# The engines' hardware loops written out as straight code in a layer-norm, attention and FWHT-FFN kernel

**Profile.** The page is one execution under the profiler, slowest core; times in us unless marked ns, Lnnn a source line. Parts: engine busy times, 40 slices in busy tenths (PEclk is TensorE's granted clock), DMA queues, the critical chain, the costliest instruction groups (busy, mean ns, idle before and its releaser), DMA issues.

```text
span 1112.3 us, 19968 instructions
## 1 busy us (share of the span) xinstructions
PE 988.1 (89%) x6132; PEld 455.0 (41%) x6132; DVE 876.9 (79%) x1156; ACT 648.5 (58%) x1244; POOL 91.3 (8%) x157
## 2 busy tenths in 40 slices
PE   3789999999999689999989989988989998999983
PEld 2677987987987312222222222222222222222211
DVE  5958568568566699999989988989988998999911
ACT  2223123123124058877867877877777786787781
POOL 4501011011010000000000000000000001001000
PEclk9899999999999769999999999999999999999997
DMA  5010010010001101211211211101112212121101
GB/s 172 20 48 25 24 47 23 24 47 27 21 28 40 54 25 32 58 45 28 59 35 37 57 32 35 51 24 53 33 37 56 67 40 56 51 57 38 49 22 48
DMA packets 52204, 47.94 MB, mean 43 GB/s; under 512 B 21168, under 2 KB 37808, under 8 KB 52144
## 3 DMA queue, kind: packets, MB, share of 16 engines
q1 hardware_dynamic: 47280, 45.46, 14.3%
q10 hardware_dynamic: 4864, 1.84, 0.7%
HBM read 31.78 MB, written 11.01 MB: 38 GB/s over the span
## 4 chain that ended last, share of the span: by engine, by line
PE 59%; DVE 16%; ACT 13%; issue 8%; ACTq 2%; DMA 1%; DVEq 0%; SPq 0%; POOLq 0%
PE ps L947 20%; PE ps L1093 19%; PE ps L1079 13%; ACT work L684 10%; DVE negmax L886 8%; PE ps L1055 3%; DVE hid_p L790 3%; PE ps L1049 2%; DVE work L784 1%; ACT osum L672 1%; ACT work L631 1%; DVE xn L711 1%; ACTq L597 1%; PE ps L999 1%; DVE nsin_sb L779 1%
## 5 line engine op out<-in xcount | busy, mean ns | idle before, releaser
L684 ACT ACTIVATE work<-ps 128x512 f32<-128x512 f32 x1024 | 534.4, 604 | 183.0 <-PE ps L1079 169.4
L886 DVE TENSOR_REDUCE negmax<-ps 128x2 f32<-128x1024 f32 x512 | 600.6, 1217 | 43.8 <-PE ps L1049 32.1
L1079 PE MATMUL ps<-q,k 50*128 50x512 f16 x1024 | 313.2, 389 | 35.3 <-ACT work L684 15.9
L1049 PE MATMUL ps<-k,w2h 48*128 48x512 f16 x1024 | 269.5, 398 | 14.1 <-DVE negmax L886 13.0
L1093 PE MATMUL ps<-work,v 128*32 128x512 f32 x2048 | 277.6, 614 | 2.4
L1079 PEld LDWEIGHTS ps<-q,k 50*128 50x128 f16 x1024 | 79.0, 95 | 378.7 <-ACT work L684 341.1
L947 PE MATMUL ps<-xnt_p,w_p 128*128 128x512 f32 x768 | 190.6, 401 | 11.4 <-DVE w_p L855 7.0
L631 ACT ACTIVATE work<-ps 128x512 f32<-128x512 f32 x64 | 38.3, 598 | 230.0 <-PE ps L947 139.9
L947 PEld LDWEIGHTS ps<-xnt_p,w_p 128*128 128x128 f32 x768 | 142.7, 190 | 45.1 <-DVE w_p L855 7.3
L947 PE MATMUL ps<-w2t_p,hid_p 128*128 128x256 f32 x768 | 90.6, 279 | 2.2 <-DVE hid_p L790 2.0
L947 PEld LDWEIGHTS ps<-w2t_p,hid_p 128*128 128x128 f32 x768 | 89.0, 188 | 4.3 <-DVE hid_p L790 4.3
(11 more groups left out here) (72 smaller groups left out, 409.4 us busy)
## 6 DMA issues: line engine op xcount, KB each, us to landing
qk_parts<-qkp SPq DMA_DIRECT2D x16, 384.0 KB, 2.9
w2h<-qk_parts SPq DMA_DIRECT2D x96, 64.0 KB, 2.5
k<-qk_parts SPq DMA_DIRECT2D x192, 32.0 KB, 1.8
q<-qk_parts SPq DMA_DIRECT2D x96, 64.0 KB, 2.3
x_in<-in_x SPq DMA_DIRECT2D x8, 512.0 KB, 3.3
x_in<-osum SPq DMA_DIRECT2D x128, 32.0 KB, 1.9
xn<-recip_rows SPq DMA_DIRECT2D x32, 128.0 KB
out<-y SPq DMA_DIRECT2D x3, 1024.0 KB, 5.6
```

The source lines that it names most:

```text
L684: nc.scalar.activation(prob[j % 2][:, h, :], ps[:, 4 + u % 3, :], ACT.Exp, scale=scale_reg).then_inc(exp_done, 1)
L886: nc.vector.tensor_reduce(negmax[m % 2][:, half, :, j, t % (ST // QB)], two, AX.X, ALU.max, negate=True).then_inc(ring_free, 1)
L1049: m = pe.matmul(two[:, e, :], q1[p][rows, j, t * P:(t + 1) * P], k1[p][rows, half * 512:(half + 1) * 512], start=True, stop=True)
L1079: pe.matmul(ps[:, 4 + u % 3, :], k2[p][rows, kt * P:(kt + 1) * P], q2[p][rows, h // 2, half * 512:(half + 1) * 512], start=True, stop=True ...
```

**Old kernel.**

| what | value |
|---|---|
| median time of 3 runs | 1113.12 us (1112.04 to 1113.93) |
| profiled execution | 1114.09 us, its span 1112.3 us |
| mean granted clock of TensorE | 0.965 of full |
| busy: PE / VectorE / ScalarE / GpSimd | 89% / 79% / 58% / 8% of the span |
| chain that ended last: PE / VectorE / ScalarE / issue | 59% / 16% / 13% / 8% |
| instruction fetch queues | q8 19 packets, 0.31 MB; q14 41 packets, 0.34 MB |

**Computes.**

```python
xn = _layernorm(x)
out = x + attn(xn) + ffn(xn)

# attn: 16 query heads of 16, 2 key/value groups
q = (xn @ wq + bq).reshape(b, s, 16, 16); k, v = ... .reshape(b, s, 2, 16)
q = (q * cos + rotate_half(q) * sin) * hd ** (-0.5)
k = k * cos + rotate_half(k) * sin
scores = einsum('bqhd,bkhd->bhqk', q, repeat(k, 8)) * hd ** (-0.5)
attn = softmax(scores)
out = einsum('bhqk,bkhd->bqhd', attn, repeat(v, 8)).reshape(b, s, d) @ wo + bo

# ffn: D 256, H 1024
hidden = fwht(silu(xn @ W1.T) * (xn @ W3.T))
out = hidden @ W2.T
```

**Change tried.** Every `Fori` becomes a Python `for`, so that all blocks and all iterations are written out one behind the other in each engine's program. i is then a constant: wait values and addresses are constants too, and there is no branch back. The instructions that work on data, and their order on each engine, are the same.

```diff
@@ block.sync
-            with sp.Fori(0, NBLK - 2) as i:
+            for i in range(0, NBLK - 2):
                 store_parts(i)
                 ...
-            with sp.Fori(1, NIT - 3) as i:
+            for i in range(1, NIT - 3):
                 refill(i, False, False, False)
-            with sp.Fori(NIT - 3, NIT - 1) as i:
+            for i in range(NIT - 3, NIT - 1):
                 refill(i, False, False, True)
@@ block.gpsimd
-            with pool.Fori(1, NBLK) as i:
+            for i in range(1, NBLK):
                 norm_scale(i)
                 residual(i)
...
-            with pool.Fori(1, NIT - 1) as i:
+            for i in range(1, NIT - 1):
                 iteration(i, False, False)
@@ block.scalar
-            with act.Fori(1, NBLK - 1) as i:
+            for i in range(1, NBLK - 1):
                 stage1(i, False, False)
...
-            with act.Fori(1, NIT - 1) as i:
+            for i in range(1, NIT - 1):
                 iteration(i, False, False)
@@ block.vector
-            with dve.Fori(1, NBLK - 1) as i:
+            for i in range(1, NBLK - 1):
                 stage1(i, False, False)
...
-            with dve.Fori(1, NIT - 1) as i:
+            for i in range(1, NIT - 1):
                 iteration(i, False, False)
@@ block.tensor
-            with pe.Fori(1, NBLK - 1) as i:
+            for i in range(1, NBLK - 1):
                 stage1(i, False, False)
...
-            with pe.Fori(1, NIT - 1) as i:
+            for i in range(1, NIT - 1):
                 iteration(i, False, False)
```

**Predicted.** Straight steps were taken as bound by TensorE without a gap. Returns 17.5 us, steps 12, iteration 1's projection about 1 and first-phase blocks 1.5 make 32 us: 1113 - 32 = 1081 us, range 1075 to 1088 us.

**Outcome.** New time over old: 0.9708, so faster.

The changed kernel took 1081.93 us (median of 4 runs, 1081.05 to 1083.06) against 1113.53 us for the kernel before beside it: a ratio of 0.9708, 95% interval 0.9672 to 0.9744.

A forecast was written before the change was run, and what follows sets the result against it.

The forecast's parts named there:

- The return: ScalarE's attention loop, iteration boundaries: return plus register-form opening steps cost 3.50 us, five times, 17.5 us.
- What lies in the return: Within the 3.50 us per boundary: 2.10 us is ScalarE alone, the rest address and wait arithmetic ahead of the projection.
- The step: Inside attention iterations: loop step 2.475 us, straight 2.42 or 2.39; 0.07 us over 28 steps, 2.0 us per iteration, 12 us.
- The projection's arithmetic in iteration 1: Attention iteration 1, with no return ahead of it: the output projection's arithmetic goes, about 1 us.
- The blocks of the first phase: First phase, bound by TensorE with little register work: 1.5 us gained, an estimate.
- The sum: Whole kernel: 17.5, 12 and about 1 us make 30.5 us; with 1.5 us for first-phase blocks, 32 us.
- The way to a slower kernel: Longer program stalls ScalarE at some twenty page ends, 42 us against 32 gained, 1123 us; slower given 0.03.

**Why the prediction was right, and where one of its steps missed.**

The main cause of the 3% is one loop on one engine: ScalarE's over the attention iterations. With that loop alone written out the kernel took 1086.99 us against 1116.70 us for the kernel before beside it, a ratio of 0.9738, where the whole change reached 0.9708; with everything straight and that loop alone put back it took 1107.87 us. It cost in two ways: its five returns, 14.9 us in all, and 2.10 us of longer steps in each of six iterations, 12.6 us. Iterations 1 to 6 fell by 30.3 us in all.

- **The return.** The prediction set 3.50 us for each of five returns together with the first register-form steps of the next iteration, from the difference between a looping boundary and a falling-through one. Right in size. With ScalarE returning once instead of five times, an iteration without a return took 85.66 us, the one boundary was 2.92 us longer than its neighbours, and the kernel ran at 0.9894 of before. In the kernel before, iterations 1 to 6 took 528.84 us, so its five returns cost 2.98 us each in the mean. Another 0.48 us is arithmetic in the five steps up to the output projection, read from iteration 1, which has no return ahead of it (15.51 us in the loop, 15.03 us straight). 5 x 2.98 = 14.9 us.
- **What lies in the return.** Here a step missed. The prediction took 2.1 us for ScalarE's stall and laid the rest, 1.4 us, on address and wait arithmetic ahead of the output projection. The arithmetic is 0.48 us. About 1.0 us of that rest is TensorE's clock: behind each return of the kernel before the granted clock dropped to the lower of its two levels, 0.66 of full over 5 us, and a pair of score matmuls took 0.43 us there instead of 0.22. The first two steps of an iteration behind a return take 6.05 us together, 5.02 without one. So the 3.50 us are about 2.0 us idle, 1.0 us slow clock and 0.5 us arithmetic, and the trace of the kernel before had shown all three. Two returns bear the clock's part out, because the clock stayed at full behind them: the two steps took 5.01 us with ScalarE's two waits before an exponential written in the other order (6.00 to 7.27 us behind the other four returns), and 5.32 us with everything straight but ScalarE's loop (6.03 to 6.29 us).
- **Why the return is dear on ScalarE.** In one iteration of the kernel before, the trace holds about 303 instructions of ScalarE, 172 of VectorE and about 1,270 of TensorE. All three return within half a microsecond of each other; TensorE and VectorE have their next instruction after 0.3 us and no fetch, ScalarE after 2.8 to 3.5 us with a fetch of 8,192 bytes in between. When VectorE's body was made three iterations long, its single return cost 3.19 us, with 2.38 us idle and a fetch. The Trainium skill, "Runtime: NRT & Kernel Launch", Instruction fetch mechanics, says that a taken branch to code outside the engine's window forces a fetch before execution goes on, and that TensorE's instruction memory is four times that of most engines. The trace agrees on the fetch: from the first return on, the queue that carries ScalarE's code moved 27 blocks in the kernel before and 8 with ScalarE's loop alone straight. It agrees with more room on TensorE, whose queue moved nothing from 559 to 1019 us while about 1,270 instructions went round. The 512 instructions that the page gives most engines are not the length of a body that returns free here: 303 on ScalarE were already too many, and the measurement decides.
- **The step.** The prediction took 0.07 us from each of 28 further steps, 2.0 us per iteration, for ScalarE's register work between exponentials. Right: an iteration without a return fell from 85.66 to 83.08 us, 2.58 us, which is the 0.48 us of the first five steps and 2.10 us of the other 27. It is sharper than register work at large: one operation, about 0.09 us with the time until the exponential starts, stood behind the score tile's arrival, on a cycle TensorE - ScalarE - TensorE of 2.47 us. Exchanging the two waits so that another operation came last gave 2.39 us, the pace of TensorE alone, with all the register work kept. Not all of the 2.58 us is ScalarE's: with its loop alone straight, an iteration still took 83.56 us, 0.48 us more than 83.08, and the chain went through register operations of VectorE at the output projections.
- **The projection's arithmetic in iteration 1**, about 1 us in the prediction, was set too large: its first five steps fell from 15.51 to 15.03 us.
- **The blocks of the first phase**, 1.5 us as an estimate: the first exponential of iteration 0 came at 397.14 us instead of 398.34 us. But over the five traces that keep the blocks' loops, it lay between 396.41 and 399.56 us, so this term is neither confirmed nor refuted, and that it fits the total may be luck.
- **The sum.** Forecast for the attention 30.5 us; iterations 1 to 6 fell from 528.84 to 498.50 us, 30.3 us. Forecast 1081 us, measured 1081.93 us. The terms add up as set, but the one that holds the return was explained in part by the wrong thing.
- **The way to a slower kernel**, stalls of ScalarE in the longer code that were to take it to 1123 us, did not come: the fetch queues carried 1.05 MB instead of 0.65 MB, and iterations 1 to 6 run at 83.1 us and the full granted clock.

What stays open: a kernel in which ScalarE's loop tells its sequencer ahead where the branch back goes was written, but there is no measurement of it. So that the fetch itself is the stall follows from the fetch in the trace and from the body's length, not from taking the fetch away. How long a body may be before its return gets dear was not measured between 172 and 303 instructions.

**What to carry to other kernels.**

If one iteration is already straight code, compare it step by step with the looped ones: the trace of the kernel before then holds the whole price of the loop. Unroll first the engine whose return shows idle time with "issue" as its end, and look for half a clock behind it; the length of the body alone does not tell, as TensorE's, the longest here, returned in 0.3 us. Several iterations per trip buy the same in proportion (one return instead of five gave 1.1% here). Where an engine stands in a tight cycle with another, look at which wait's register operation comes last, since 0.08 us in nearly every one of some 190 steps was worth about as much as the returns (2.10 us in each of six iterations, against 2.98 us in each of five returns).

**What the runs showed of the hardware that was not expected.**

- Two microseconds without work for ScalarE and TensorE cost half as much again behind them: about 1.0 us more at the lower of TensorE's clock levels, five times over in the kernel before. It does not follow every such stop: in two of the other kernels one return of five had the full granted clock behind it.
- A loop can fetch its own code anew on every trip: with ScalarE's loop, q14 carried 27 blocks of 8,192 bytes from the first return to the end of the loops, without it 8.
- The order of two waits on one instruction matters in opposite ways in the two forms: in the loop, with the score tile's wait written second, the step is 2.39 us, with it first 2.47 us; in straight code it is 2.46 us second and 2.39 us first.
